# Rotary products on VectorE, the scaling of the keys on GpSimd

## The edit

GpSimd's machines a and b now scale the keys. Both rotary products of a unit are done whole on VectorE, in machines x (sequence a) and y (sequence b) of their own, so that the order string places them freely. The sine product becomes one instruction over both halves, which reads the halves of each head in reverse order. The order strings of all four engines are new.

```diff
 
 ORDER = {
     "pe": (
-        "aaaaasaasaatstttbtstvtbttvtbbtstbbtvtstbtbtvtstaaataaatvtstaatavtabbtbbtatatvtabbtaatavabbabsbaabbsb"
-        "btbbtvbtaabtsvbbaasatatvtbbatavabbaaabbaabbaabbabbabbaabbsbababsbtsbtbvtstaatvtaatvatbabvaabbabaabab"
+        "aaaaasaasaatstbtbttvtstbbttvstbbtbtbtvtstaaataaatvstaatatatvtsatatatvtbbatabtbatvtabtbatsvabbabsbttb"
+        "bvbbtaabbtbbvsbbaasatatvtabtbavabbaaabbaaabbaabbabbaabbsbbaabbsbbttsvtbbtsvtaaatavtabbtavaabbabaabab"
         "bbbbb"),
     "act": (
-        "aaaaaaeaeeeeekeeeeaebkeeecbekecbbbbeekeecbebeekeceeekeceeaeekcaaakcaaaaacaaabbaeabbebbbebbebbbebbeae"
-        "eaaabbaabaabaaababaabbbbaebabbebeeebbeeeaaaabbbb"),
+        "aaaaaaeaeeeaekeebebeekeceebbbbekeceebeebkeceeeekceeaeakeceaaekeeacaaaakcaaacaeabebebbebbbbbbbbbbeeae"
+        "aeaabbaaaababaaaaabbbbababbeeebbbeebbeeeaaaabbbb"),
     "dve": (
-        "aaaammmmarmmmramrmkmrkmkmrmkmrkmrkmbrkbkmmkmbrmkrmkmmkmbrkrmkmmkmrrkmkmakmrmrkakkaaakkaaakaaaaaabaaa"
-        "ammbrbbmbmkrbbbbkrbbbbcrkbbbbbkmmcramrkmrkrcakkcaaababaaabbabaaabaaaabababaaabmbbbbbmbbrbbmmrkbbrmbr"
-        "kmrckrmkmkrckrakckacabaaaabbbbbb"),
+        "aaaammmmarmmmrmamrkmkmrkbmrkmkrmbkmmrmkmrbkmrkmbrkmkmmkmrrmkmakmrkmarkmmkmakamarkrkaakxxxxakakakxxxx"
+        "mmbrmrkbrkmbbcbrkbbbyybyybkyyyycmmarmrmkrkarckkcaaababaaaaabxxbbaxxabaxbbxxxbmbbmyyyybrmbrmkrbkmyyky"
+        "yrrmckmrckmrkarckkaacbaaaabbbbbb"),
     "pool": (
-        "lllnlnnnnnnnnnnnnnnnaaaannbnbnbbnnnnaaaabbnbnbnnnnnn"),
+        "lllnlnnnnnnnnnnnnnnnaaaannnnbbbbnnnnaaaabbnnnbbnnnnn"),
 }
 
 
@@ -254,20 +254,23 @@
         ctx_kept2 = sem("ctx_kept2")
 
         names = ("ln_xc ln_sq ln_var ln_log ln_rstd ln_xn ln_h qk_ps qz kz v_ps v_sb wo_ps res sh l_qk l_raw l_sq l_ss "
-                 "l_max l_rn l_newton l_rawk l_cos l_sin l_v l_v_sb l_v_mid l_qkT_ps l_qkT w1_ps gg u w2_ps res2 o").split()
+                 "l_max l_rn l_newton l_rawk l_rot l_v l_v_sb l_v_mid l_qkT_ps l_qkT w1_ps gg u w2_ps res2 o").split()
         S = {n: [sem(f"{n}{s}") for s in range(NS)] for n in names}
         N_KZ = 1
         MODS = (7, 7 + 6)
 
         block = ctx.enter_context(nc.Block())
 
-        def sine(engine, done, s, l, n, lo, hi):
+        def halves(x):
+
+            return x.rearrange("p (a h b d) -> p a h b d", a=2, b=2, d=DH // 2)
+
+        def sine(engine, done, s, l, n):
 
             engine.tensor_tensor(
-                rot2[s][:, n, :].rearrange("p (a h d) -> p a h d", a=2, d=DH)[:, :, :, lo:lo + DH // 2],
-                raw[s][:, n, :].rearrange("p (a h d) -> p a h d", a=2, d=DH)[:, :, :, hi:hi + DH // 2],
-                table[:, l, n % NT, 1, :, lo:lo + DH // 2].rearrange("p a (b d) -> p a b d", b=1)
-                .broadcast_to([P, 2, HL // 2, DH // 2]), ALU.mult).then_inc(done, 1)
+                halves(rot2[s][:, n, :]), halves(raw[s][:, n, :])[:, :, :, ::-1],
+                table[:, l, n % NT, 1].rearrange("p a (o b d) -> p a o b d", o=1, b=2).broadcast_to(
+                    [P, 2, HL // 2, 2, DH // 2]), ALU.mult).then_inc(done, 1)
 
         def mlp_places(s, l):
 
@@ -349,22 +352,17 @@
                         p.shape), ALU.mult).then_inc(normed, 1)
                     yield
 
-            def cosines(s):
-
-                pool.wait_ge(tabled, DEPTH * NT * 3)
+            def keys(s):
                 for l in range(DEPTH):
                     for n in range(NU):
                         pool.wait_ge(S["l_raw"][s], l * NU + n + 1)
-                        pool.wait_ge(S["l_rawk"][s], l * NU + n + 1)
-                        nc.gpsimd.tensor_tensor(
-                            rot1[s][:, n, :].rearrange("p (a h d) -> p a h d", a=2, d=DH),
-                            raw[s][:, n, :].rearrange("p (a h d) -> p a h d", a=2, d=DH),
-                            table[:, l, n % NT, 0].rearrange("p a (b d) -> p a b d", b=1).broadcast_to(
-                                [P, 2, HL // 2, DH]), ALU.mult).then_inc(S["l_cos"][s], 1)
-                        sine(nc.gpsimd, S["l_cos"][s], s, l, n, DH // 2, 0)
+                        pool.wait_ge(S["l_newton"][s], 3 * (2 * l + n // NT + 1))
+                        k = raw[s][:, n, UW // 2:].rearrange("p (h d) -> p h d", d=DH)
+                        nc.gpsimd.tensor_tensor(k, k, rn[s][:, n, HL // 2:].rearrange("p (h b) -> p h b", b=1).broadcast_to(k.shape),
+                                                ALU.mult).then_inc(S["l_rawk"][s], 1)
                         yield
 
-            follow("pool", l=scales(), n=norms(), a=cosines(0), b=cosines(1))
+            follow("pool", l=scales(), n=norms(), a=keys(0), b=keys(1))
 
         N_ZERO = NS
 
@@ -574,8 +572,7 @@
                         need(*(("l_v_sb", s, (l + 1) * NT) if n else ("l_raw", s, (l + 1) * NU)))
                     else:
                         need("l_qkT", s, k - 1)
-                    need("l_cos", s, 2 * k + 2)
-                    need("l_sin", s, k + 1)
+                    need("l_rot", s, 2 * k + 2)
                     for j in range(HL // 2):
                         cols = slice(j * P, (j + 1) * P)
                         mm(DB[n % 2][s][:, cols], rot1[s][:, n, cols], ident, start=j == 0, stop=False, is_transpose=True)
@@ -901,14 +898,6 @@
                     need("l_ss", s, l * NU + (g + 1) * NT)
                     V_.tensor_scalar(ss[s][:, of, :], ss[s][:, of, :], NORM_EPS2, None, ALU.max).then_inc(S["l_max"][s], 1)
 
-                def sines(n):
-
-                    need("l_raw", s, l * NU + n + 1)
-                    need("l_rawk", s, l * NU + n + 1)
-                    if l == 0:
-                        dve.wait_ge(tabled, DEPTH * NT * 3)
-                    sine(V_, S["l_sin"][s], s, l, n, 0, DH // 2)
-
                 def refine(g):
 
                     n = 2 * l + g
@@ -922,17 +911,23 @@
                     V_.scalar_tensor_tensor(rn[s][:, of, :], rsq[s][:, of, :], 1.5, rn[s][:, of, :], ALU.add, ALU.mult
                                             ).then_inc(S["l_newton"][s], 1)
 
-                def keys(n):
-                    need("l_newton", s, 3 * (2 * l + n // NT + 1))
-                    need("l_raw", s, l * NU + n + 1)
-                    k = raw[s][:, n, UW // 2:].rearrange("p (h d) -> p h d", d=DH)
-                    V_.tensor_tensor(raw[s][:, n, UW // 2:].rearrange("p (h d) -> p h d", d=DH), k,
-                                     rn[s][:, n, HL // 2:].rearrange("p (h b) -> p h b", b=1).broadcast_to(k.shape), ALU.mult
-                                     ).then_inc(S["l_rawk"][s], 1)
-
-                for step, n in ((sums, 0), (sums, 1), (bound, 0), (refine, 0), (keys, 0), (keys, 1), (sums, 2), (sines, 0), (sums, 3),
-                                (bound, 1), (sines, 1), (refine, 1), (keys, 2), (keys, 3), (sines, 2), (sines, 3)):
+                for step, n in ((sums, 0), (sums, 1), (bound, 0), (refine, 0), (sums, 2), (sums, 3),
+                                (bound, 1), (refine, 1)):
                     step(n)
+                    yield
+
+            def rotary(s):
+                dve.wait_ge(tabled, DEPTH * NT * 3)
+                for k in range(DEPTH * NU):
+                    l, n = k // NU, k % NU
+                    need("l_rawk", s, k + 1)
+                    V_.tensor_tensor(
+                        rot1[s][:, n, :].rearrange("p (a h d) -> p a h d", a=2, d=DH),
+                        raw[s][:, n, :].rearrange("p (a h d) -> p a h d", a=2, d=DH),
+                        table[:, l, n % NT, 0].rearrange("p a (b d) -> p a b d", b=1).broadcast_to(
+                            [P, 2, HL // 2, DH]), ALU.mult).then_inc(S["l_rot"][s], 1)
+                    yield
+                    sine(V_, S["l_rot"][s], s, l, n)
                     yield
 
             def mlp(s, l):
@@ -972,7 +967,7 @@
                     shift(s, yT)
                 yield
 
-            follow("dve", m=maxima(), k=keeps(), r=inverses(), c=ctx_keeps(),
+            follow("dve", m=maxima(), k=keeps(), r=inverses(), c=ctx_keeps(), x=rotary(0), y=rotary(1),
                    a=sequence(0, start, values, enter, qkv, mlp), b=sequence(1, start, values, enter, qkv, mlp))
 
 
```

## The program it belongs to

```python
h = shift_token(x)
q, k, v = split(h @ wqkv)                    # 8 heads of 64
q = l2norm(q) * q_scale
k = l2norm(k) * k_scale
q = q * cos * scale + rotate_half(q) * sin * scale
k = k * cos / scale + rotate_half(k) * sin / scale
o = local_attention(q, k, v)                 # windows of 64, mask, softmax
x = x + o @ wo
h = layernorm(shift_token(x)) @ w1 + b1
x = x + (a * gelu(g)) @ w2 + b2              # a, g = the halves of h
```

## Baseline

| | |
|---|---|
| time, median of 3 runs | 195.62 us (195.02 to 196.78) |
| profiled execution, its own time | 195.6 us |
| its span on the slowest core | 193.8 us (cores 191.2 to 193.8) |
| busy: PE, DVE, ACT, POOL | 163.4, 134.6, 130.0, 80.6 us |
| chain that ended last: PE, DVE, ACT, issue, DMA, POOL | 51, 24, 12, 7, 3, 1% |

### Profiler output for the unedited kernel

One profiled execution on the slowest core, in us unless ns is written; L12 is line 12 of the kernel. 1 busy time (PEld: TensorE's weight loads), 2 busy tenths in 40 slices (PEclk: granted clock), 3 DMA queues, 4 the chain that ended last, 5 costly groups with the idle time before them and its releaser, 6 DMA issues.

```text
span 193.8 us, 3864 instructions; the slowest of 8 cores (191.2 to 193.8 us)
## 1 busy us (share of the span) xinstructions
PE 163.4 (84%) x1266; PEld 109.4 (56%) x1266; DVE 134.6 (69%) x494; ACT 130.0 (67%) x404; POOL 80.6 (42%) x98
## 2 busy tenths in 40 slices
PE   6699769799999899979695969996799487898863
PEld 4474346555675655754374848653256376677652
DVE  0237773787658556997999774742989999886552
ACT  2335986879796467569941885399686688632863
POOL 0060954616554403672598250000737879440000
PEclk9856957999999999999999999999799969999999
DMA  5998500000000000200020000000020200000000
GB/s 144 265 322 288 194 0 0 0 3 0 0 5 0 0 2 3 54 2 2 3 54 0 3 0 3 0 0 2 2 54 0 56 2 3 2 0 3 0 27 27
DMA packets 2963, 7.39 MB, mean 38 GB/s; under 512 B 512, under 2 KB 1280, under 8 KB 2816
## 3 DMA queue, kind: packets, MB, share of 16 engines
q1 hardware_dynamic: 2656, 6.63, 11.4%
q10 hardware_dynamic: 288, 0.53, 1.2%
HBM read 5.84 MB, written 0.26 MB: 32 GB/s over the span
## 4 chain that ended last, share of the span: by engine, by line
PE 51%; DVE 24%; ACT 12%; issue 7%; DMA 3%; POOL 1%; DVEq 0%; ACTq 0%; POOLq 0%
PE ps_t L435 7%; PE ps_v L455 5%; PE ps_d L555 5%; PE ps_d L538 5%; DVE prob_local L806 4%; PE ps_d L600 4%; DVE probT L826 4%; PE ps_s L404 4%; PE ps_d L521 4%; DMA wmod<-in_wmod 3%; PE ps_v L475 3%; DVE rot L266 2%; PE ps_d L581 2%; DVE rsq L919 2%; ACT prob_causal L633 2%
## 5 line engine op out<-in xcount | busy, mean ns | idle before, releaser
L359 POOL TENSOR_TENSOR rot<-raw,table 128x512 f32<-128x512 f32 x16 | 21.6, 1352 | 40.4 <-DVE raw L929 40.4
L342 POOL TENSOR_TENSOR prob_causal<-prob_causal,inv_causal 128x256 f32<-128x256 f32 (+1 forms) x32 | 25.7, 826 | 24.4 <-DVE inv_causal L833 24.4
L633 ACT ACTIVATE prob_causal<-prob_causal,nmx_causal 128x128 f32<-128x128 f32 x64 | 28.4, 447 | 8.6 <-DVE nmx_causal L791 8.3
L826 DVE COPY probT<-ps_t 128x384 f32<-128x384 f32 (+1 forms) x40 | 24.3, 607 | 11.8 <-PE ps_t L435 11.5
L641 ACT ACTIVATE prob_local<-prob_local,nmx_local 128x128 f32<-128x128 f32 x64 | 24.9, 394 | 8.0 <-DVE nmx_local L806 7.9
L555 PE MATMUL ps_d<-w_qkv,hs 128*128 128x512 f32 x48 | 25.5, 645 | 1.3 <-DVE hs L857 0.6
L348 POOL TENSOR_TENSOR prob_local<-prob_local,inv_local 128x512 f32<-128x512 f32 x16 | 16.7, 1050 | 16.4 <-DVE inv_local L837 16.4
L435 PE MATMUL ps_t<-tables,prob_causal 128*128 128x128 f32 x96 | 18.2, 302 | 2.7 <-DVE probT L826 2.6
L581 PE MATMUL ps_d<-tables,rot 128*128 128x128 f32 x64 | 15.9, 288 | 5.3 <-POOL rot L266 3.3
L435 PEld LDWEIGHTS ps_t<-tables,prob_causal 128*128 128x128 f32 x96 | 11.2, 149 | 13.8 <-issue 11.8
L806 DVE CUSTOM_DVE_ANT_0 prob_local<-ps_s,masks,rn 128x128 f32<-128x128 f32 x64 | 18.3, 345 | 0.3 <-PE ps_s L420 0.2
(11 more groups left out here) (113 smaller groups left out, 364.8 us busy)
## 6 DMA issues: line engine op xcount, KB each, us to landing
w_qkv<-in_wqkv SPq DMA_DIRECT2D x1, 1536.0 KB, 13.9
vl<-vl SPq DMA_DIRECT2D x8, 128.0 KB, 2.3
w<-in_w SPq DMA_DIRECT2D x1, 768.0 KB, 15.9
w_v<-in_wv SPq DMA_DIRECT2D x1, 512.0 KB, 7.9
w_oa<-in_wo_a SPq DMA_DIRECT2D x1, 512.0 KB, 9.4
w_ol<-in_wo_l SPq DMA_DIRECT2D x1, 512.0 KB, 14.8
wmod<-in_wmod ACTq DMA_DIRECT2D x1, 384.0 KB, 6.7
w<-in_w SPq DMA_DIRECT2D x1, 384.0 KB, 15.5
```

Source lines behind the costliest of these rows:

```text
L342: last = nc.gpsimd.tensor_tensor(p, p, inv[0][:, two, t:t + 1].broadcast_to(p.shape), ALU.mult)
L359: nc.gpsimd.tensor_tensor(rot1[s][:, n, :].rearrange("p (a h d) -> p a h d", a=2, d=DH), raw[s][:, n, :].rearrange("p (a h d) -> p a h d", ...
L633: A(p[:, cols], p[:, cols], ACT.Exp, scale=-1.0, bias=nmx[0][:, slot, t:t + 1], accum_out=sums[0][:, slot, t:t + 1]).then_inc(exped, 1)
L826: V_.tensor_copy(probT[m][:, i % NPT[m], :], ps_t[:, 0:n]).then_inc(kept, 1)
```

## A guess before measuring

It took VectorE to bound the 142-165 us stretch (busy 21.64 of 23.00 us). Fewer collisions about pay for the added work, shorter last units add gain: about 2 us gained, 193.7 us, range 190.8 to 197.2.

## Timing with the edit

Faster: a run takes 4.2% less time than it did.

The kernel after takes 187.67 us, against 195.44 us before on the same chip; the ratio is 0.958, with a 95% interval of 0.951 to 0.964. One of the four executions of the kernel after took 202.35 us, with one die's cores at a lower granted clock; such executions are left out of every ratio here but not out of the medians in us. The span of the profiled execution went from 193.8 to 185.8 us (cores 181.4 to 185.8). Busy times: TensorE 159.8, VectorE 130.9, ScalarE 125.8, GpSimd 56.0 us. So GpSimd lost 24.6 us of busy time, and VectorE, which took the work over, lost 3.7.

What follows compares the result with a forecast made beforehand.

Steps and rivals of the forecast that it cites:

- the direction: Whole kernel: forecast faster, about 2 us gained; chances faster by over 1% 0.47, within 1% 0.30, slower by over 1% 0.23.
- the sum's sign: Whole kernel: added VectorE work, fewer collisions and shorter last units together were to gain about 2 us.
- VectorE's added 8 us: Rotary units on VectorE: two whole products replace a half product and a scaling, about 0.5 us more per unit, 8 in all.
- fewer collisions with GpSimd: VectorE's half products and small neighbours beside GpSimd's products, shared memory port: 4 to 5 us saved in the 142-165 us stretch.
- shorter ends of units: Last unit's keys' scaling and products: 3.1 us before, about 0.8 plus 1.4 after, 0.9 less; two or three on the path.
- the busy balance: VectorE, stretch from 142 to 165 us: 4 us of added work about paid for by 4 to 5 us fewer collisions.
- 0.6 to 0.8 us for each of eight units: Collision saving per unit, 142 to 165 us: 0.3 to 0.4 us on the product, as much on its small neighbours.
- The prediction's rival: VectorE gets 8 us, collisions stay, row maxima and copies come later; half on the path: 199 us; slower by over 1% 0.23.
- The estimate for a product of 512 columns: Rotary products on VectorE: no row had one, so the reduction over 512 columns at 0.68 us stood in.

## Review

### Why the direction was right and the size wrong

**The main cause is the new order strings.** With the new orders and the old division of work the kernel took 189.65 us (ratio 0.968), with both 187.67 us (0.958). The prediction of 193.7 us, 2 us gained, summed only the division of work and put nothing down for the orders. That is the step that failed: the orders alone gave 3.2%, about 6 us, and the whole change 7.8 us. That the direction was right is partly luck, because the part that the prediction did sum loses time in the old orders.

**What the orders do.** They start sequence a's local layer while the other sequence still keeps TensorE busy, and fill VectorE's gaps with it. In the first part a's input to the local layers comes at 55.93 us instead of 66.14, inside the causal attention. Sequence b's own input hardly moves (85.83 and 84.57 us); the saving shows behind it, where the way to a's first residual shrinks from 24.0 to 19.2 us. VectorE was busy for 20.70 of 23.60 us there before and is for 16.69 of 18.70 after:

```profile
85.80:109.40 23.60, 19.15 (x192) 13.29 (x196) 20.70 (x67) 16.41 (x62) 13.66 (x13) 1.00 0.05 13
...
84.60:103.30 18.70, 16.23 (x144) 11.08 (x144) 16.69 (x53) 11.61 (x36) 4.59 (x7) 1.00 0.07 16
```

In these rows of the windows table, before and then after, the stretch and its length are followed by the busy times of TensorE, its weight loads, VectorE, ScalarE and GpSimd, with the number of instructions, and the granted clock. In the second part VectorE's timeline before shows two gaps in sequence b's MLP (in brackets, us and what ended them), and a's first product (L266) only behind b's input to the next layer (L864):

```profile
131.54 0.48 DVE L959 SCALAR_TENSOR_TENSOR rot<-ps_d,cols,rot 128x256 f32<-128x256 f32 x1 [2.41 <-ACT rot L730]
...
135.60 0.17 DVE L917 TENSOR_TENSOR rsq<-rn 128x16 f32<-128x16 f32 x1 [2.77 <-ACT rn L711]
...
138.28 0.28 DVE L864 COPY hs<-yT 64x256 f32<-64x256 f32 x1
...
139.33 1.37 DVE L266 TENSOR_TENSOR rot<-raw,table 128x256 f32<-128x256 f32 x1
```

After, the first two units are rotated (L924, L270) ahead of that input (L861), in the stretch where VectorE was idle:

```profile
128.95 0.48 DVE L954 SCALAR_TENSOR_TENSOR rot<-ps_d,cols,rot 128x256 f32<-128x256 f32 x1 [1.41 <-ACT rot L727]
129.35 0.68 DVE L924 TENSOR_TENSOR rot<-raw,table 128x512 f32<-128x512 f32 x1
129.95 0.69 DVE L270 TENSOR_TENSOR rot<-raw,table 128x512 f32<-128x512 f32 x1
...
131.93 0.68 DVE L924 TENSOR_TENSOR rot<-raw,table 128x512 f32<-128x512 f32 x1
132.53 0.69 DVE L270 TENSOR_TENSOR rot<-raw,table 128x512 f32<-128x512 f32 x1
...
133.73 0.28 DVE L861 COPY hs<-yT 64x256 f32<-64x256 f32 x1
```

VectorE's load falls in the crowded stretch behind: from b's input to a's second residual it was 31.56 us busy of 34.20 before and 27.25 of 30.20 after. The row before:

```profile
138.30:172.50 34.20, 28.63 (x289) 20.51 (x288) 31.56 (x114) 24.16 (x90) 23.46 (x24) 0.91 0.07 17
```

Splitting the orders in time confirms both portions: all with the new division, new orders only up to about the end of b's first local layer gave 192.22 us, only behind it 195.27 us, nowhere 200.25 us, in both parts 187.67 us. What exactly in the strings of the first part saves the time, the earlier entry or the arrangement of the shared stretch behind it, wasn't separated, and that the lower load of VectorE is what shortens the two stretches is read from the traces and not tested by itself.

**The division by itself: the sum's sign was wrong in the old orders.** The prediction held that VectorE's added 8 us would be about paid for by fewer collisions with GpSimd, and that shorter ends of units would leave a gain of 2 us. With the division alone the kernel took 200.25 us against 195.14 us before. VectorE's busy time rose only from 134.6 to 135.3 us in the profiles, so the busy balance was judged well, though its terms were loose: 0.6 to 0.8 us for each of eight units make 4.8 to 6.4 us and not 4 to 5, and six of the eight units are rotated between 142 and 165 us. Compared stage by stage, each time on cores whose granted clock was the same in that stage, the division costs an estimated 2.4 us: 1.3 between a's input to the local layers and b's, 1.1 from there to a's first residual, 0.3 between b's second layer and a's second residual and 0.1 behind it, less 0.4 in b's MLP. The rest of the 5 us goes with a lower granted clock, 0.88 in stretches where cores of the kernel before had 1.00; over all executions the mean over the cores was 0.947 with the division alone and 0.964 before. Whether the division brings that clock on stays open. The prediction's rival, products on VectorE that delay the maxima and copies behind them, was priced at 199 us. The number is close to what the division does without new orders, but its mechanism, the delay of maxima and copies, was not tested apart from the clock.

**In the new orders the division is worth about 1%.** The ratios are 0.958 (0.951 to 0.964) with it and 0.968 (0.964 to 0.973) without, and the intervals touch; a small gain is likely and not proven by these times. The traces point the same way: from a's input to the local layers to the end it took 127.4 us with both parts and 128.6 us with the orders alone, each on a core whose granted clock was 1.00 throughout. So the two parts depend on each other: the division costs 2.6% in the old orders, and in the new ones it doesn't.

**The collisions were read rightly, for the products.** VectorE's half product took 411 ns at best, 868 in the median and 1502 at worst before; the whole products after take 682 and 680 in the median. One small instruction of the refinement with two inputs in SBUF fell from 541 to 175 ns in the mean, but mostly by its new place: with the new orders and the old division it took 233 ns, with the division alone 395. With GpSimd's old work put back as products that nobody reads the kernel took 206.83 us, and VectorE's whole products 1167 and 1313 ns. The estimate for a product of 512 columns, taken from a reduction at 680 ns, was right. The Trainium skill, page "SBUF — State Buffer", section "SBUF: two separate sides", describes VectorE's and GpSimd's common pair of ports as a lock held for a whole instruction, which also hits VectorE instructions with two SBUF inputs. The runs agree: the products with two inputs grow from about 0.7 to 1.2 and 1.3 us beside GpSimd's, and the reduction with one input stays at 680, 679 and 678 ns with GpSimd's work, without it and with it again. One input does not protect every instruction: a small one with one tensor input (128x16, on the sums) took 244 ns in the mean before, 167 after and 365 with the work put back.

**The shorter end of a unit came true and brought less than forecast.** Keys' scaling and the two products took 3.1 us on the chain before, and the scaling 0.61 and the products 0.68 each after, about 2.0 us; the prediction had 2.2. From two or three such ends it took its gain of 2 us. TensorE's waits for the rotary products were 4.0 us in all before, 3.3 with the division alone and 3.2 after, so about 0.7 us of that came.

### What to carry to other kernels

Where a change moves work between engines and brings new orders, price the orders as a part of their own: look for gaps of the receiving engine in the stretch ahead (here 2.4 and 2.8 us in an MLP) and ask whether the moved work's inputs could be there by then. Moving work onto the engine that bounds a stretch can lose in the old order and be harmless in a new one, so test the two parts apart before judging either. Count GpSimd's elementwise work as a cost on VectorE too where VectorE's instructions beside it read two operands from SBUF: here, put back as dead work right behind each pair of scalings, it cost the kernel 19 us. And compare stretches of two kernels on cores with the same granted clock: of the 4.0 us that one stretch lost with the division alone, 2.9 went with the clock.

### What was not expected of the hardware

GpSimd's scaling of 256 columns of keys by a factor broadcast along 64 columns took 612 ns in the mean, where its product of 256 columns with a table took 832 beside VectorE's work. VectorE's 16 scalings of the same keys had taken 451 ns each in the mean.

TensorE's granted clock differed between the cores of one execution of one program. With the division alone, the stretch from b's input to the local layers to a's first residual took 25.05 us on the four cores that kept 1.00 in it, and 27.97 us on the three at 0.88, a mean of time at the full level of 2.4 GHz and at the lower one of 1.2. In the kernel before it took 23.98 us on four cores at 1.00 and 25.6 on four at 0.93. On the profiled core of the run with the division alone the clock stood at half from 87.5 to about 90.5 us, behind 1.5 us in which TensorE was busy for 0.18, and again at about 107 to 111 us, behind 1.5 us with 0.10. Another core was as idle in the same two places (0.31 and 0.06 of 1.5 us) and kept 1.00 behind both, so what brings the clock down stays open.
